# Two graph attention layers on 8 cores: rows without neighbours leave the main path, one test of the reciprocals is added

**Trace summary.** One profiled execution on the slowest core, in us unless ns is written; L12 is line 12 of the kernel. 1 busy time (PEld: TensorE's weight loads), 2 busy tenths in 40 slices (PEclk: granted clock), 3 DMA queues, 4 the chain that ended last, 5 costly groups with the idle time before them and its releaser, 6 DMA issues. The chain is left out here.

```text
span 848.9 us, 22049 instructions; the slowest of 8 cores (842.7 to 848.9 us)
## 1 busy us (share of the span) xinstructions
PE 645.9 (76%) x9606; PEld 627.2 (74%) x9606; DVE 680.7 (80%) x918; ACT 722.0 (85%) x853; POOL 104.1 (12%) x171
## 2 busy tenths in 40 slices
PE   0579877785998589885877859875896758778894
PEld 0478877784988589885877849875896758778894
DVE  2589878967898788967889589977798677979876
ACT  0499999879787979879998999879997599889864
POOL 4331000100101010110101001010010100020102
PEclk9999999998999989998999879999999889989997
DMA  9999999999999999999999999999999999999900
GB/s 144 84 86 86 86 86 87 86 88 84 79 85 86 88 85 86 87 87 86 85 86 86 87 86 86 86 87 85 86 88 85 85 86 87 86 86 88 84 8 16
DMA packets 19253, 71.04 MB, mean 84 GB/s; under 512 B 2128, under 2 KB 2512, under 8 KB 19024
## 3 DMA queue, kind: packets, MB, share of 16 engines
q0 software_dynamic: 18432, 67.12, 94.9%
q1 hardware_dynamic: 576, 2.36, 1.1%
q10 hardware_dynamic: 144, 0.10, 0.0%
HBM read 270.63 MB, written 0.26 MB: 319 GB/s over the span
## 5 line engine op out<-in xcount | busy, mean ns | idle before, releaser
L901 PE MATMUL acc<-G,a 128*128 128x130 f16 x7776 | 519.2, 229 | 109.5 <-DVE a L1218 105.7
L901 PEld LDWEIGHTS acc<-G,a 128*128 128x128 fp8e4 x7776 | 499.9, 102 | 120.2 <-DVE a L1218 107.2
L639 ACT ACTIVATE a<-srow,bigd 128x1024 uint8<-128x1024 f32 x448 | 475.2, 1137 | 24.8 <-PE acc L901 24.6
L1210 DVE TENSOR_TENSOR a<-ring,a 128x1024 uint32<-128x1024 uint32 x98 | 119.8, 1222 | 90.2 <-ACT a L639 73.9
L473 POOL DMA_DIRECT2D ring<-adj x105 | 56.7, 540 | 610.8 <-DVE a L1218 600.6
L1200 DVE TENSOR_TENSOR entries<-entries,ring 128x1024 uint32<-128x1024 uint32 x99 | 120.7, 1219 | 0.0
L1218 DVE TENSOR_TENSOR a<-ring,a 128x1024 uint32<-128x1024 uint32 x98 | 119.5, 1219 | 0.0
L947 PE MATMUL S<-late 128*128 128x130 f16 x384 | 50.3, 220 | 20.1 <-issue 20.1
L674 ACT ACTIVATE late<-srow,bigd 128x1024 uint8<-128x1024 f32 x56 | 59.5, 1135 | 0.0
L947 PEld LDWEIGHTS S<-late 128*128 128x128 fp8e4 x384 | 37.7, 98 | 21.2 <-issue 21.2
L947 PE MATMUL S<-late,kept 128*128 128x130 f16 x384 | 50.5, 222 | 0.0
(11 more groups left out here) (191 smaller groups left out, 661.5 us busy)
## 6 DMA issues: line engine op xcount, KB each, us to landing
ring<-adj POOLq DMA_DIRECT2D x105, 512.0 KB, 23.0
kept<-adj POOLq DMA_DIRECT2D x18, 512.0 KB, 53.2
late<-adj POOLq DMA_DIRECT2D x5, 512.0 KB, 92.9
xs<-x SPq DMA_DIRECT2D x1, 1792.0 KB, 15.4
xs<-x SPq DMA_DIRECT2D x1, 256.0 KB, 3.4
out<-ex SPq DMA_DIRECT2D x2, 128.0 KB, 2.7
wp<-weights ACTq DMA_DIRECT2D x1, 98.0 KB, 3.6
```

What stands on the lines that cost most here:

```text
L639: r = nc.scalar.activation(to[:, b], srow_of(0, g)[:, 0:rows], ACT.Relu, bias=bigd[0][:, blocks * l + b:blocks * l + b + 1], scale=BIG)
L901: r = nc.tensor.matmul(chunk(g, k), tile[:, n, b * P:(b + 1) * P].bitcast(FP8), G0[:, near_blocks * l + n, c].rearrange("p t e -> p (t e)" ...
L1210: tts(u32(to), u32(tile), u32(to), ALU.bitwise_and).then_inc(a1_ready, 1)
```

**Timings so far.**

| what | us |
|---|---|
| time, median of 3 runs | 854.06 (853.06 to 856.65) |
| profiled execution, span of the slowest core (core 7) | 848.9 |
| spans of the other cores | 842.7 to 848.1 |
| TensorE, busy | 645.9 (76%) |
| VectorE, busy | 680.7 (80%) |
| ScalarE, busy | 722.0 (85%) |
| GpSimd, busy | 104.1 (12%) |
| VectorE in 780 to 790, busy | 9.59 of 10 |
| ScalarE in 780 to 790, busy | 9.94 of 10 |
| ScalarE's entry check (L686), one | 3.69 |

**Task.**

```python
def gat(h, adj, W, a1, a2):              # layer 0: h @ W, layer 1: h @ W.T
    Wh = h @ W
    e = leaky_relu((Wh @ a1)[:, None] + (Wh @ a2)[None, :], 0.2)
    attention = softmax(where(adj > 0, e, -9e15), axis=1)
    return elu(attention @ Wh)
# x is 8192 x 64 (float32), adj is 8192 x 8192 (int32, symmetric, with its diagonal)
for layer in range(2):
    x = x + gat(relu(layernorm(x)), adj, ...)
```

**Modification.** The code that treats rows with a zero denominator leaves the fast path: the accumulated sums of rectified rows, their two products on TensorE, the copies of them, the zero tests, the corrections of the quotients and the mean rows of layer 1. All reciprocals of layer 0 are kept in one tile, and GpSimd tests at the end that none is over 1e38; where one is, the general path computes the result.

```diff
+MOST_SHARE = 1e38
...
-        small = sb("small", [P, 3, NB])
-        alone = sb("alone", [P, NB])
+        shares = sb("shares", [P, JB])
+        end_shares = sb("end_shares", [P, NB])
...
-                ts(fits[:, 12:12 + JOBS - CHECKED], far[:], TILE * LEAST, None, ALU.is_le).then_inc(flags_ready, 1)
+                ts(fits[:, 12:SHARE_FITS], far[:], TILE * LEAST, None, ALU.is_le)
+                pool.wait_ge(v_ready, NG)
+                ts(fits[:, SHARE_FITS:NEAR_FITS], shares[:], MOST_SHARE, None, ALU.is_le).then_inc(flags_ready, 1)
...
-                if m == LAST_CHUNK:
-                    nc.scalar.activation(hT[:, n], S[0][:, n], ACT.Relu).then_inc(hT_ready, 1)
-                    return
-                nc.scalar.activation(hT[:, n], S[0][:, n], ACT.Relu,
-                                     accum_out=hsum[:, layer, m - MB * layer:m - MB * layer + 1]).then_inc(hT_ready, 1)
+                nc.scalar.activation(hT[:, n], S[0][:, n], ACT.Relu).then_inc(hT_ready, 1)
...
-            def sum_nodes(layer):                      # TensorE, twice
-                pe.wait_ge(hsrep_ready, layer + 1)
-                scratch_free()
-                r = nc.tensor.matmul(S[0][:, 0:F], hsrep[:], wstack[layer], start=True, stop=(layer == 0))
-                if layer == 1:
-                    blocks = size(LAST_CHUNK)
-                    for n in range(blocks):
-                        r = nc.tensor.matmul(S[0][:, 0:F], ones[:], whc[:, n, 1:E], start=False, stop=(n == blocks - 1))
-                r.then_inc(csum_done, 1)
...
-            def sum_nodes(layer):                      # VectorE, twice
-                chunks = NG - 1 if layer else MB
-                dve.wait_ge(hT_ready, MB + layer * (NG - 1))
-                if layer == 1:
-                    dve.wait_ge(csum_done, 1)
-                then(nc.vector.tensor_reduce(hs1[:, layer:layer + 1], hsum[:, layer, 0:chunks], AX.X, ALU.add))
-                nc.vector.tensor_copy(hsrep[:], hs1[:, layer:layer + 1].broadcast_to([F2, P])).then_inc(hsrep_ready, 1)
-
-            def copy_csum(layer):
-                dve.wait_ge(csum_done, layer + 1)
-                nc.vector.tensor_copy(csum[:, layer, 1:E], S[0][:, 0:F]).then_inc(csum_ready, 1)
...
                 then(tts(nd[:, n], R[:, n, 0], R[:, n, 1], ALU.add))
-                then(ts(small[:, 0, n], nd[:, n, 0], 0.0, None, ALU.is_equal))
-                if q > SMALL:
-                    return
-                if q == 0:
-                    nc.vector.tensor_copy(alone[:], small[:, 0])
-                then(stt(small[:, 1, n], small[:, 0, n], float(N), nd[:, n, 0], ALU.mult, ALU.add))
-                then(nc.vector.reciprocal(small[:, 2, n], small[:, 1, n]))
+                then(nc.vector.reciprocal(shares[:, rows_of(MB + q)], nd[:, n, 0]))

             def quotients(q):
-                blocks = GROUPS[q][1]
-                n = slice(0, blocks)
-                dve.wait_ge(csum_ready, 1)
-                if q > SMALL:
-                    for b in range(blocks):
-                        r = stt(nd[:, b], csum[:, 0], small[:, 0, b:b + 1], nd[:, b], ALU.mult, ALU.add)
-                    then(r)
-                    then(nc.vector.reciprocal(small[:, 2, n], nd[:, n, 0]))
-                    tts(v[:, n], nd[:, n, 1:E], wide(small[:, 2, n], F), ALU.mult).then_inc(v_ready, 1)
-                    return
-                then(tts(v[:, n], wide(small[:, 0, n], F), csum[:, 0, 1:E].unsqueeze(1).broadcast_to([P, blocks, F]), ALU.mult))
-                then(tts(v[:, n], v[:, n], nd[:, n, 1:E], ALU.add))
-                tts(v[:, n], v[:, n], wide(small[:, 2, n], F), ALU.mult).then_inc(v_ready, 1)
+                n = slice(0, GROUPS[q][1])
+                tts(v[:, n], nd[:, n, 1:E], wide(shares[:, rows_of(MB + q)], F), ALU.mult).then_inc(v_ready, 1)
...
-            def mean_rows():
-                dve.wait_ge(csum_ready, 2)
-                then(tts(part, wide(alone[:], E), csum[:, 1].unsqueeze(1).broadcast_to([P, NB, E]), ALU.mult))
...
             # combine(h), run for both halves at the end
                 then(tts(nd[:, n], by_part[:, :, 0], by_part[:, :, 1], ALU.add))
-                then(tts(nd[:, n], nd[:, n], part[:, n], ALU.add))
```

More of the change, by code:

```diff
@@ L139, in fast @@
         xs = sb("xs", [P, JB, F])
-        part = xs[:, NB:NB + 9].rearrange("p n f -> p (n f)")[:, 0:NB * E].rearrange("p (n e) -> p n e", e=E)
-        Gend = xs[:, NB + 9:NB + 26].rearrange("p n f -> p (n f)")[:, 0:NB * C2].bitcast(F16).rearrange(
+        Gend = xs[:, NB:NB + 17].rearrange("p n f -> p (n f)")[:, 0:NB * C2].bitcast(F16).rearrange(
             "p (n c t e) -> p n c t e", n=NB, c=2, t=2)
@@ L167, in fast @@
         ab = [sb("ab0", [P, JB, 2]), sb("ab1", [P, NB, 2])]
[L168 to L171, removed]
         wp = sb("wp", [F2, F + F2 + 4])
@@ L195, in fast @@
         span = sb("span", [P, 2])
-        FITS, NEAR_FITS = 32, 30
+        SHARE_FITS = 12 + JOBS - CHECKED
+        NEAR_FITS = SHARE_FITS + JB
+        FITS = NEAR_FITS + 2
         fits = sb("fits", [P, FITS])
@@ L238, in fast @@
         srow_ready = sem("srow_ready")
-        hsrep_ready = sem("hsrep_ready")
-        csum_done = sem("csum_done")
-        csum_ready = sem("csum_ready")
         tcol_ready = sem("tcol_ready")
@@ L516, in _ @@
             nc.gpsimd.memset(whc[:, :, 0:1], 1.0).then_inc(consts, 1)
-            nc.gpsimd.memset(csum[:, :, 0:1], float(N)).then_inc(consts, 1)
             nc.gpsimd.memset(ones[:], 1.0).then_inc(consts, 1)
@@ L520, in _ @@
             nc.gpsimd.memset(middle[:], MIDDLE).then_inc(consts, 1)
-            pool.wait_ge(consts, 8)
+            pool.wait_ge(consts, 7)
             nc.gpsimd.affine_select(out=ident[:], in_=ident[:], compare_op=ALU.not_equal, fill=1.0, base=0,
@@ L568, in rectify @@
                     act.wait_ge(wh_done, m)
-                n, layer = slice(0, size(m) // 2 * P), layer_of(m)
-                if m == LAST_CHUNK:
-                    nc.scalar.activation(hT[:, n], S[0][:, n], ACT.Relu).then_inc(hT_ready, 1)
-                    return
-                nc.scalar.activation(hT[:, n], S[0][:, n], ACT.Relu,
-                                     accum_out=hsum[:, layer, m - MB * layer:m - MB * layer + 1]).then_inc(hT_ready, 1)
+                n = slice(0, size(m) // 2 * P)
+                nc.scalar.activation(hT[:, n], S[0][:, n], ACT.Relu).then_inc(hT_ready, 1)
             def copy_wh(m):
@@ L797, in _ @@
         def _(pe):
-            turns, mults, srows, units, sums, refs = [0], [0], [0], [0], [0], [0]
+            turns, mults, srows, units, refs = [0], [0], [0], [0], [0]
             begun = []
@@ L808, in scratch_free @@
                     pe.wait_ge(srow_ready, srows[0])
-                if sums[0]:
-                    pe.wait_ge(csum_ready, sums[0])
                 if refs[0]:
@@ L871, in spread_srow @@
                 srows[0] += 2
-            def sum_nodes(layer):
-                pe.wait_ge(hsrep_ready, layer + 1)
-                scratch_free()
-                r = nc.tensor.matmul(S[0][:, 0:F], hsrep[:], wstack[layer], start=True, stop=(layer == 0))
-                if layer == 1:
-                    blocks = size(LAST_CHUNK)
-                    for n in range(blocks):
-                        r = nc.tensor.matmul(S[0][:, 0:F], ones[:], whc[:, n, 1:E], start=False, stop=(n == blocks - 1))
-                r.then_inc(csum_done, 1)
-                sums[0] += 1
             def products(s, blocks):
@@ L1017, in _ @@
             for s in SLOTS:
-                if s == SLOTS[0]:
-                    sum_nodes(0)
                 if (g := srow_due(K_SROW, s)) is not None:
@@ L1049, in _ @@
             last_products(q - 1)
-            sum_nodes(1)
             last_products(q)
@@ L1053, in _ @@
             pe.wait_ge(checks_made, 2)
-            pe.wait_ge(csum_ready, 2)
             nc.tensor.matmul(S[1][:, 0:FITS], ones[:], fits[:], start=True, stop=True).then_inc(counted, 1)
@@ L1070, in prepare @@
                 if layer == 0:
-                    dve.wait_ge(consts, 8)
+                    dve.wait_ge(consts, 7)
                     nc.vector.tensor_copy(turned_w[0][:], bank[0:F, 0:F2]).then_inc(w_ready, 1)
@@ L1371, in combine @@
                 then(tts(nd[:, n], by_part[:, :, 0], by_part[:, :, 1], ALU.add))
-                then(tts(nd[:, n], nd[:, n], part[:, n], ALU.add))
             def finish(h):
                 n = slice(h * HB, (h + 1) * HB)
-                then(nc.vector.reciprocal(small[:, 2, n], nd[:, n, 0]))
-                tts(v[:, n], nd[:, n, 1:E], wide(small[:, 2, n], F), ALU.mult).then_inc(v_ready, 1)
+                then(nc.vector.reciprocal(end_shares[:, n], nd[:, n, 0]))
+                tts(v[:, n], nd[:, n, 1:E], wide(end_shares[:, n], F), ALU.mult).then_inc(v_ready, 1)
                 dve.wait_ge(v_ready, NG + 1 + h)
@@ L1448, in _ @@
                 if s == SLOTS[0]:
-                    sum_nodes(0)
                     weights(0)
```

(3 more changed lines are left out.)

**Effect.** The edit hardly moved the run time (-0.48%).

The changed kernel takes 849.15 us (median of 20 runs, 846.23 to 853.88), the kernel before 853.53 us (20 runs, 850.16 to 856.93). The medians are 4.4 us apart. The ratio is 0.9952, with a 95% interval of 0.9938 to 0.9965: 4.1 us less, between 3.0 and 5.3.

What follows compares the result with a forecast made beforehand. The prediction took the matrix loads to bound most of the kernel, until about 806 us. Group 7's 1.2, accumulator reads' 0.3 and the end's 2.2 make 3.7 us, with group 6's 0.5 about 4.2: 849.8 us, 8 in 10 between 846.3 and 853.2.

Steps and rivals of the forecast that it cites:

- The matrix traffic sets the pace: Most of the kernel, until about 806 us: loads set the pace; VectorE's savings in the first groups count nothing.
- ScalarE absorbs some more: Before the last stretch: ScalarE, busier than VectorE over the span, hides some more of VectorE's savings; no separate size.
- The end, 2.2 us: Plain chain at the end: reduction and copy 0.3 us, zero test, wait and corrections 0.95, two additions 0.9; sum 2.2.
- The two additions: One addition fewer in each half of the end: 2 x 0.46 = 0.9 us gained.
- The zero test, the wait and the corrections: In the end's chain: removing the zero test, the wait behind it and the two corrections gives 0.95 us.
- Group 7 of the target blocks, 1.2 us: VectorE there loses 1.3 us of work, runs without idle time, and ScalarE waits for it: about 1.2 us gained.
- group 6, 0.5 us: Group of blocks ahead of group 7: perhaps 0.5 us gained, added after the other terms.
- group 8: VectorE loses 0.7 us there, but ScalarE is inside an entry check of 3.69 us: nothing gained.
- The accumulator reads, 0.3 us: Accumulator reads behind the rectified chunks, 0.2 us each: 0.3 us gained.
- The new test on GpSimd costs nothing: Test of 64 reciprocals, about 0.3 us, delays the counts, which end about when the first exponentials want ScalarE.
- The way to 859 us: Strongest rival: shifted ScalarE and TensorE order, clock falls in one more stretch, 5 us lost; slower by over 0.5%: 0.06.

**Why the prediction was right in its sum, and where it was not.**

The forecast was 849.8 us, 4.2 us less than 854.06; measured were 849.15 us, 4.1 us less by the ratio. That the two agree to 0.1 us is in part luck: 1.7 us of the forecast were put on two groups of blocks where the traces show no such gain, and the traces place only 3.1 us of the measured gain. The main cause of the outcome: the loads of the adjacency tiles set the pace up to the last tile, so that of all removed work little more than what lies behind the last tile was gained. From the last landing of a tile to the end of the span the kernel took 34.4 us before and 31.3 after, while the loads themselves took as long as before (697.8 and 698.5 us from the 16th landing to the last).

**"The matrix traffic sets the pace; work that VectorE loses before the last stretch turns into an earlier wait for the same tile."** Right, and shown twice. With VectorE's removed work in groups 0 to 8 (13 us) put back alone, the kernel took 849.06 us, no more than the changed one; VectorE's wait for tiles fell from 29.8 us to 11.0 us (medians over the cores). And with a quarter of the data of 86 tiles not loaded, the same change was worth 15.4 us (840.2 against 824.8 us) instead of 4.1. By the profile a core reads 270.6 MB in about 811 us, up to the last landing, 334 GB/s. The Trainium skill, in the section "Specifications (TRN2)" of "HBM Reference", gives about 358 GB/s as the effective share of a core when both cores of a memory domain stream; the trace is 7% under that figure, and agrees that little is left.

**"ScalarE absorbs some more."** Not what mattered here. ScalarE is busy for 720 us, the most of all engines, and yet of the 12.8 us that VectorE worked less up to the last landing, 12.2 came through once the loads were shorter.

**The end, 2.2 us.** Right in the sum and nearly in its terms. The zero test and two corrections in the last group, the reduction and copy ahead of it and one addition in each half of the end are gone from the chain. From the last group's sums to the end it took 25.8 us before and 23.8 after, and the reduction and copy ahead of those sums took 0.33 us more. The two additions gave 0.92 us, as forecast. The zero test, the wait and the corrections were put at 0.95 us; from the last group's sums to the first sum of the two halves the chain is 0.74 us shorter (13.78 and 13.04 us). That makes 2.0 us with the reduction and copy. Another 0.35 us lies behind VectorE's last operation (4.31 and 3.96 us), where the cores scatter by 0.4 to 1.2 us; the forecast had no term for it. Together 2.3 of the 3.1 us behind the last landing are accounted for. The mean rows and the copy ahead of them, 0.95 us of VectorE's work in the end, gave nothing: VectorE's wait for ScalarE there grew from 0.16 to 1.29 us. With work of the same shapes as the chain's put back in the end alone, 2.2 us came back between the last landing and the end; the timed runs showed only 0.8 us of it, with 2.2 us inside their interval.

**Group 7 of the target blocks, 1.2 us, and group 6, 0.5 us.** This is the step that failed. It read from the slowest core of one execution that VectorE worked there (near 780 us) without idle time, and took that stretch for one behind the loads, although the same forecast has the DMA engines at nine tenths until 806 us. It isn't behind them: tiles land until 811 us. After the change ScalarE waits 2.65 us and VectorE 2.72 us for tiles between 785 and 794 us (core 0), where before ScalarE had not waited and VectorE 0.68 us. From 760 us on VectorE's wait for tiles is 0.0 us before the change, 5.3 us after it, and 0.2 us again with the groups' work put back (medians over the cores). What group 7 saved is in those waits. All groups together, group 8 included, which had been put at nothing, gave about 0.8 us, the difference between 32.1 and 31.3 us from the last landing to the end with and without their work. A VectorE that is less behind when the last tiles come would do that; but the cores' values overlap, so even the 0.8 us isn't certain.

**The accumulator reads, 0.3 us.** Only 0.18 us were seen, in one place: on core 0, from the start of ScalarE's rectification of the last but one group to its copy of the product, it took 2.10 us before and 1.92 after. No run took them out or put them back alone.

**The new test on GpSimd costs nothing.** Right, with no room to spare. It took 0.38 us (forecast about 0.3), and on core 7 ScalarE was done with the counts that follow the test at 833.87 us, just ahead of the end of VectorE's product for the first exponentials, 833.95 us. GpSimd on core 7 of the kernel after:

```profile
832.26 0.26 POOL L494 TENSOR_SCALAR fits<-far 128x8 f32<-128x8 f32 x1
832.59 0.38 POOL L496 TENSOR_SCALAR fits<-shares 128x64 f32<-128x64 f32 x1
```

ScalarE on the same core, with no idle time noted ahead of the exponentials (before, it had 0.90 us there):

```profile
833.51 0.23 ACT L783 ACTIVATE counts<-S 1x84 f32<-1x84 f32 x1
833.65 0.18 ACT L783 ACTIVATION_READ_ACCUMULATOR counts<-S 1x1 f32 x1
833.74 0.13 ACT L784 COPY counts<-S 1x2 f32<-1x2 f32 x1
833.99 0.42 ACT L683 ACTIVATE ex<-v 128x256 f32<-128x256 f32 x1
```

**The way to 859 us, by a clock that falls in one more stretch.** It didn't come: the granted clock, a mean over the cores, was 0.926 before and 0.924 after, and the time fell.

What stays open: the traces account for 3.1 us, the timed runs say 4.1 us with an interval from 3.0 to 5.3. Whether the missing microsecond is there at all, the runs don't tell. The execution's time also moves with the loads: the last tile landed between 809.3 and 814.1 us on the cores of the profiled run before, and between 809.9 and 818.2 us after.

**What to carry to other kernels.**

Where a stream of loads has no idle share (1.02 by the windows here) and runs to near the end, an engine's saving is worth what it shortens between the last landing and the end, as it was here; measure that stretch first, before and after. A stretch in which an engine shows no idle time isn't thereby free of the loads: if it works one microsecond faster, it may wait one microsecond for the next tile, so ask when that tile lands. To see what a change of an engine's work would be worth without the loads, shorten the loads in both kernels and compare those.

**What the runs showed of the hardware.**

The kernel before was nearly balanced. With a quarter of the data of 86 tiles not loaded, VectorE never waited for a tile, and the stretch from the 16th to the last landing took 682.0 us; with full loads it took 697.8 us. So the pace of the engines together, with TensorE, VectorE and ScalarE busy for 76, 80 and 85% of the span in the kernel before, and the pace of a load stream without idle share were within 3% of each other.

A ScalarE operation with an accumulated sum shows a second instruction behind it of 0.18 to 0.20 us, whatever the operation's size (0.28 us for 128 columns, 3.70 us for 4,096).
